# A graph network's dense row chain, cut into parts that the edge stages carry

**Profile.** How to read it: one execution, slowest core, us unless ns; L and a number is a source line. 1 busy time by engine, 2 the same in 40 slices (tenths; PEclk the granted TensorE clock), 3 DMA queues, 4 the chain that set the end, 5 groups by cost and what they waited for, 6 DMA issues and landing times. The chain is left out here.

```text
span 4437.5 us, 54781 instructions
## 1 busy us (share of the span) xinstructions
PE 2908.7 (66%) x13218; PEld 2095.1 (47%) x13218; DVE 2588.8 (58%) x7447; ACT 1853.7 (42%) x4985; POOL 2531.6 (57%) x2608
## 2 busy tenths in 40 slices
PE   3555547888888888856566547875453333994695
PEld 2333324666666666634333324553443332984453
DVE  5555545666666666657666656885444664005884
ACT  0000005555555555536555553332443554331485
POOL 5777753444444444414355547885776875772376
PEclk9777777888887888868777768897666565675555
DMA  3444432222222222226545554332554554551342
GB/s 98 111 113 108 114 93 70 84 85 85 83 84 81 83 86 83 84 68 185 148 113 156 159 149 117 107 109 79 154 162 128 158 150 123 156 162 40 114 150 76
DMA packets 748530, 500.12 MB, mean 113 GB/s; under 512 B 52376, under 2 KB 705665, under 8 KB 748228
## 3 DMA queue, kind: packets, MB, share of 16 engines
q1 hardware_dynamic: 689926, 435.12, 33.8%
q0 software_dynamic: 51200, 49.58, 4.9%
q10 hardware_dynamic: 7200, 13.14, 1.0%
HBM read 330.24 MB, written 210.09 MB: 122 GB/s over the span
## 5 line engine op out<-in xcount | busy, mean ns | idle before, releaser
L1141 POOL TENSOR_TENSOR dense_u<-dense_x,c_b_p 125x1024 f32<-125x1024 f32 x100 | 235.0, 2350 | 695.5 <-DMA dense_x<-in_x 695.5
L1234 PE MATMUL dense_psO<-row_out,dense_x1T 128*125 128x130 f32 x1600 | 377.9, 324 | 16.2 <-DVE dense_out L1345 12.2
L1996 PE MATMUL conv_psA<-c_L_gnn_W,conv_agg 128*128 128x128 f32 x800 | 186.9, 428 | 301.9 <-DVE conv_agg L2044 301.9
L1235 PE MATMUL dense_psO<-hidden_out,dense_hT 128*125 128x130 f32 x1600 | 363.9, 315 | 0.0
L1234 PEld LDWEIGHTS dense_psO<-row_out,dense_x1T 128*125 128x125 f32 x1600 | 308.8, 233 | 99.7 <-issue 97.2
L366 DVE TENSOR_SCALAR h_hot_w<-h_row_nof,h_partsf 128x1024 bf16<-128x1024 int16 x400 | 175.4, 492 | 256.8 <-PE h_ps L412 256.4
L1996 PEld LDWEIGHTS conv_psA<-c_L_gnn_W,conv_agg 128*128 128x128 f32 x800 | 173.6, 329 | 315.7 <-DVE conv_agg L2044 315.7
L1372 POOL DMA_INDIRECT found<-node_table,src_ix x200 | 289.7, 1449 | 53.5 <-issue 46.8
L2443 POOL DMA_INDIRECT out<-b_out,out_ix x200 | 199.4, 997 | 184.3 <-ACT b_out L2432 124.0
L1235 PEld LDWEIGHTS dense_psO<-hidden_out,dense_hT 128*125 128x125 f32 x1600 | 296.8, 230 | 0.0
L557 POOL DMA_INDIRECT l_src<-d,found x200 | 248.1, 1241 | 70.5 <-issue 54.9
(11 more groups left out here) (376 smaller groups left out, 8108.4 us busy)
## 6 DMA issues: line engine op xcount, KB each, us to landing
dense_x<-in_x SPq DMA_DIRECT2D x100, 500.0 KB
out<-dense_out SPq DMA_DIRECT2D x100, 500.0 KB
s<-chain_s_x SPq DMA_DIRECT2D x75, 512.0 KB, 4.5
b_x<-d SPq DMA_DIRECT2D x100, 256.0 KB, 3.0
h_dst<-in_dst_ext ACTq DMA_DIRECT2D x50, 256.5 KB
s<-h_rows SPq DMA_DIRECT2D x50, 256.0 KB
d<-h_rows SPq DMA_DIRECT2D x50, 256.0 KB
b_src<-s SPq DMA_DIRECT2D x50, 256.0 KB
```

Of the source, the lines that this page charges most:

```text
L1141: pool.tensor_tensor(self.u[:, b], self.x[:, b], self.k.c["b_p"][0:self.P, 0:D].unsqueeze(1).to_broadcast([self.P, UT, D]), ALU.add).then_ ...
L1234: pe.matmul(self.tile(b, t), self.x1T[:, b, h, at:at + P], self.k.row_out[:], start=(t == lo), stop=False, skip_group_check=True)
L1235: last = pe.matmul(self.tile(b, t), self.hT[:, b, h, at:at + P], self.k.hidden_out[:], start=False, stop=(t == hi - 1), skip_group_check=True)
L1996: last = pe.matmul(psA[j][:, at], agg[:, j, at], c[weight][:], start=True, stop=True, skip_group_check=True)
```

**Starting point.**

| what | value |
|---|---|
| median of 3 runs | 4414.64 us |
| profiled execution, its own time | 4439.24 us |
| its span in the trace | 4437.5 us |
| TensorE matmul busy | 2908.7 us, 66% |
| VectorE busy | 2588.8 us, 58% |
| ScalarE busy | 1853.7 us, 42% |
| GpSimd busy | 2531.6 us, 57% |
| granted TensorE clock, mean | 0.741 |

**Reference program.**

```python
# layer 0: attention with softmax over the edges of a target
agg = segment_sum(v[src] * alpha[:, None], dst); x = ln(x + relu(agg @ Wp.T + bp + h))
# layer 1: edge network and two-layer perceptron
m = relu(concat([h[src], h[dst]]) @ W_edge + b_edge)
rst = (1 + eps) * h + segment_sum(m, dst);      x = ln(x + relu(rst @ W1 + b1) @ W2 + b2)
# layer 2: two graph convolutions, each with a residual
agg = segment_sum((h * out_norm)[src] * w, dst) * in_norm; h = h + relu(agg @ W + b)
# layer 3: attention with 8 heads, elu
x = ln(x + elu(segment_sum(score * (x @ kernel)[src], dst) + bias))
```

**Change tried.** The dense pass and the chain over the sources are no stages any more. One object, ChainRows, holds both: 25 units of sources and then 100 dense units, cut into 10 parts per unit, a unit's work lying 32 parts deep. Every edge stage calls it in each of its turns for a fixed number of parts (11, 5, 9, 8, 9 and 6), on every engine, half of them at each of two places. It has four PSUM banks (two for turned and hidden rows, two for row products) and copies the row products to SBUF, where the square, the gain and the last addition are done; the edge stages have the other four. The gathers of the node table move from the dense pass into the first attention sum. The edge network applies the mean-free weights and divides by a root mean square, with the square on ScalarE; the convolutions take the norm of the target into the edge's scale and add their bias by a product on TensorE. All turns are unrolled, and constants are 128 columns wide. The last softmax uses two banks and turns its terms in four steps.

```diff
+SOURCE_FROM = 0
+HOST_SUM0, HOST_MLP, HOST_CONV1, HOST_CONV2, HOST_TERMS, HOST_SUM3 = 11, 5, 9, 8, 9, 6
...
-        dense_pass(k)
         softmax0(k)
+        k.rows = ChainRows(k, lasting, ctx)
         attention0_sum(k)
-        chain_pass(k, "chain_s", D, k.tiles, k.s[0], None)
         edge_mlp(k)
         convolution(k, "conv1", k.s[2], k.d[2], None, "L2_gnn_W1", "b_conv1", k.dh)
...
+    PARTS = 10
+    GROUPS = ((0, 3), (3, 6), (6, 8))
+    AHEAD = 14
+    LENGTH = 32
...
+        self.psT = [ctx.enter_context(k.nc.psum_tensor(f"rows_psT{h}", [D, CH], F32)) for h in (0, 1)]
+        self.psZ = [ctx.enter_context(k.nc.psum_tensor(f"rows_psZ{n}", [D, CH], F32)) for n in (0, 1)]
...
+    def unit(self, n, offset):
+
+        u, rest = divmod(n - offset, self.PARTS)
+        return u if rest == 0 and 0 <= u < self.units else None
...
+    def scalar(self, act, count):
+        s, m, k = self.s, self.small, self.k
+        for n in self.span("scalar", count):
+            for g, (lo, hi) in enumerate(self.GROUPS):
+                u = self.unit(n, 11 + g)
+                if u is not None:
+                    P, b = self.height(u), u % 2
+                    if u > 1 and g == 0:
+                        act.wait_ge(s["stored_out"][b], 16 * (u // 2))
+                    act.wait_ge(s["z_ready"], 3 * u + g + 1)
...
+                act.wait_ge(s["gain_ready"], u + 1)
+                if self.is_source(u):
+                    act.wait_ge(s["x2_ready"], self.sources_before(u) + 1)
+                for t in range(UT):
+                    last = act.activation(self.z[0:P, b, t, 0:D], self.z[0:P, b, t, 0:D], ACT.Copy, scale=m["gain"][0:P, b, t:t + 1])
+                last.then_inc(s["scaled_ready"], 1)
...
+                u = self.unit(n, 10 + g)
+                if u is not None:
+                    P = self.height(u)
+                    pe.wait_ge(s["hT_ready"], 2 * u + 2)
+                    if g == 2:
+                        pe.wait_ge(s["z_kept"], 3 * u + 1)
+                    elif u > 1:
+                        pe.wait_ge(s["out_ready"], 3 * (u - 2) + (2 if g == 0 else 3))
+                    for t in range(lo, hi):
+                        h, at = t // (UT // 2), (t % (UT // 2)) * P
+                        tile = self.psZ[g % 2][0:P, (t - lo) * (D + 2):(t - lo + 1) * (D + 2)]
+                        pe.matmul(tile, self.x1T[:, h, at:at + P], k.row_out[:], start=(t == lo), stop=False, skip_group_check=True)
+                        last = pe.matmul(tile, self.hT[:, h, at:at + P], k.hidden_out[:], start=False, stop=(t == hi - 1), skip_group_check=True)
+                    last.then_inc(s["z_ready"], 1)
+            for g, (lo, hi) in enumerate(self.GROUPS):
+                u = self.unit(n, 23 + g)
+                if u is not None:
+                    P = self.height(u)
+                    pe.wait_ge(s["mixT_kept"], u + 1)
+                    if g == 2:
+                        pe.wait_ge(s["out_ready"], 3 * u + 1)
+                    else:
+                        pe.wait_ge(s["z_kept"], min(3 * (u + 1) + (2 if g == 0 else 3), 3 * self.units))
+                    pe.matmul(self.psZ[(g + 1) % 2][0:P, 0:(hi - lo) * D], self.mixT[:, 0:P], k.mix[:, lo * D:hi * D],
+                              start=True, stop=True, skip_group_check=True).then_inc(s["rest_ready"], 1)
+            u = self.unit(n, 6)
+            if u is not None:
...
+            u = self.unit(n, 6)
+            if u is not None:
+                P = self.height(u)
+                pe.wait_ge(s["x1_ready"], u + 1)
+                if u > 0:
+                    pe.wait_ge(s["hT_ready"], 2 * u)
+                if u > 1:
...
+                rows.gpsimd(pool, HOST_SUM0 // 2)
+                first = per_turn * front_turns.pop(0)
+                for n in range(first, min(first + per_turn, k.tiles)):
+                    pool.indirect_dma_start(out=k.found[:, n], out_offset=None, in_=k.table,
+                                            in_offset=bass.IndirectOffsetOnAxis(ap=k.src_ix[:, n:n + 1], axis=0),
+                                            bounds_check=k.table_a * TABLE_W - 1, oob_is_err=False).then_inc(s["found"], 16)
+                rows.gpsimd(pool, HOST_SUM0 - HOST_SUM0 // 2)
...
+                rows.scalar(act, HOST_SUM0 // 2)
                 for b in (0, 1):
                     if gathering:
                         weigh(gathering, b)
+                rows.scalar(act, HOST_SUM0 - HOST_SUM0 // 2)
...
+                rows.tensor(pe, HOST_MLP // 2)
+                for b in (0, 1):
+                    if back:
+                        pe.wait_ge(s["hT_ready"], back.at(b))
                         pe.wait_ge(s["biased_ready"], back.at(b))
                         for t in range(T):
                             at = slice(t * D, (t + 1) * D)
-                            pe.matmul(psO[j][:, at], biased[:, j, at], c["identity"][:], start=(t == 0), stop=False, skip_group_check=True)
-                        pe.wait_ge(s["hT_ready"], back.at(b))
+                            pe.matmul(psY[b][:, at], biased[:, b, at], c["identity"][:], start=(t == 0), stop=False, skip_group_check=True)
+                            last = pe.matmul(psY[b][:, at], hT[:, b, at], k.hidden_out[:, 0:D], start=False, stop=(t == T - 1), skip_group_check=True)
+                        last.then_inc(s["z_ready"], 1)
...
+                        wait_count(pe, s["h_ready"], back.n(b) - 1)
+                        pe.matmul(psA[b][:], c["ones"][0:1, :], c[bias][0:1, :].unsqueeze(1).to_broadcast([1, T, D]), start=True, stop=False, skip_group_check=True)
                         pe.wait_ge(s["sum_ready"], back.at(b))
                         for t in range(T):
                             at = slice(t * D, (t + 1) * D)
-                            last = pe.matmul(psA[j][:, at], agg[:, j, at], c[weight][:], start=True, stop=True, skip_group_check=True)
+                            last = pe.matmul(psA[b][:, at], agg[:, j, at], c[weight][:], start=False, stop=(t == T - 1), skip_group_check=True)
                         last.then_inc(s["product_ready"], 1)
...
-                        dve.wait_ge(s["scaled_ready"], back.at(b))
-                        dve.tensor_tensor(flat(u, j), flat(scaled, j), c[bias][:], ALU.add).then_inc(s["u_ready"], 1)
```

More of the change, by code:

```diff
@@ L127, in gnn_kernel @@
         convolution(k, "conv2", k.sh, k.dh, k.d[2], "L2_gnn_W2", "b_conv2", k.d[3])
-        attention3_terms(k)
-        softmax3(k)
+        k.alpha3 = sb("alpha3", [D, k.tiles, HEADS])
+        with ExitStack() as inner:
+            k.terms3 = inner.enter_context(nc.sbuf_tensor("terms3", [D, 2, HEADS, k.tiles], F32))
+            attention3_terms(k)
+            softmax3(k)
         attention3_sum(k)
@@ L1761, in turn @@
                         gather(gathering, b)
[L1762 to L1765 removed]
+                rows.gpsimd(pool, HOST_MLP)
             for b in (0, 1):
@@ L1831, in _ @@
-            turns(act, pairs, turn)
+                for b in (0, 1):
+                    if back:
+                        act.wait_ge(s["hidden_ready"], back.at(b))
+                        act.activation(hT[:, b], psY[b][:], ACT.Relu, bias=c["b_1"][:, 0:1]).then_inc(s["hT_ready"], 1)
+                rows.scalar(act, HOST_MLP // 2)
+                for b in (0, 1):
+                    if back:
+                        act.wait_ge(s["z_ready"], back.at(b))
+                        wait_count(act, s["x2_ready"], turn_of(back) - 1)
+                        act.activation(flat(z, b), psY[b][:], ACT.Copy).then_inc(s["z_kept"], 1)
@@ L1924, in turn @@
                     if gathering:
-                        hold_count(sp, s, s[used], gathering.before().at(b))
+                        wait_count(sp, s["t_ready" if ends else "h_ready"], gathering.before().at(b))
                         load_dst(gathering, b)
@@ L1936, in _ @@
                 load_dst(Pair(0, 0), b)
[L1937 removed]
+            unrolled_turns(pairs, turn)
             for j in range(BUFS):
@@ L1949, in turn @@
                         gather(gathering, b)
-                for b in (0, 1):
-                    if back and ends:
-                        j = back.buf(b)
-                        rstd(pool, s, k, D, mv[:, j], var_eps[:, j], r[:, j], back.n(b))
+                rows.gpsimd(pool, host)
             for b in (0, 1):
@@ L1960, in turn @@
             def turn(loading, gathering, front, back, older):
-                if front:
-                    for b in (0, 1):
-                        j = front.buf(b)
+                if older and ends:
+                    act.wait_ge(s["moments_ready"], turn_of(older))
+                    act.activation(both(older, sd), both(older, mv)[:, :, :, 1], ACT.Sqrt, bias=k.eps_ln[:, 0:1]).then_inc(s["root_ready"], 1)
+                rows.scalar(act, host // 2)
+                for b in (0, 1):
+                    if front:
+                        j, n = front.buf(b), front.n(b)
@@ L1977, in turn @@
```

(17 more changed lines are left out.)

1404 lines of the change are left out of this document (536 added, 868 removed).

**Estimate beforehand.** The prediction took TensorE to bound the merged stages: 2600 us of work at 85% busy gives 3060 us, plus 790 us for the graph stage, softmaxes and ends makes 3850 us, range 3560 to 4230.

**After the run.** New time over old: 1.0886, so slower.

The changed kernel takes 4809.04 us against 4411.59 us before (medians of four runs each): the ratio is 1.0886, 95% interval 1.0828 to 1.0944, so it is slower by almost 9%. The profiled execution has a span of 4803.7 us.

What follows compares the result with a forecast made beforehand.

Steps and rivals of the forecast that it cites:

- all stay under TensorE, which therefore bounds the merged stages: Merged edge stages: VectorE about 2040 us and ScalarE about 2200 us stay below TensorE's near 2600 us, taken as 85% busy.
- A term of the sum: TensorE's work in the merged stages: 1350 us for 125 units, 2555 with the edge stages, near 2600 with bias products.
- A source unit: Row chain: the 25 source units go the same cheap way as dense units instead of 18 us each.
- The floor of the prediction: Merged stages with parts hardly overlapping: 125 units of 12.8 us beside 1913 us would still end at 4300 us.
- The overlap, the point of the forecast: Edge stages: the work of 1735 us of removed stages goes into their gaps, TensorE being busy only 1205 of 1913 us.
- two scalings per unit on ScalarE: Row chain: ScalarE gets a second scaling of eight tiles per unit, 2.4 us like the first.
- the parts would wait for each other across the engines: Merged stages: a part often waits for the part before it on another engine, so TensorE is taken as 85% busy.
- The slow side: TensorE's clock in the merged stages: if denser work were granted only 0.50, 3840 + 790 = 4630 us; slower overall had chance 0.07.

**Why the prediction was wrong.**

The prediction was 3850 us, faster; the kernel came out at 4809.04 us, slower by 8.9% (8.3 to 9.4).

**The step that failed first** is "all stay under TensorE, which therefore bounds the merged stages", with TensorE taken as 85% busy as in the dense pass. TensorE was busy 71% of the six merged stages (2860 of 4015 us), ScalarE 53%, VectorE 50%, GpSimd 41%. Nothing is full. The 84% of the old dense pass belonged to its own order of instructions, with three units in flight and eight banks, and didn't carry over to the new one.

**A term of the sum was too small as well.** The forecast gave TensorE 2600 us: 1350 for 125 units of rows, 1205 for the edge stages and some 45 for the bias products. Run apart, the rows kept it busy 1485 us, and the edge stages 1420. The two convolutions alone went from 265 to 461 us, which is nearly all bias products (184 us of busy time there, 151 us in the merged kernel). At 85% busy this term would have added 306 us; the busy share costs the rest, some 650 us.

**The main cause of the measured time** is that the new row chain, by itself, is slower than the two stages that it replaces. With all its parts run in one stage of their own and nothing laced in, it took 2123 us, where dense pass and source chain had taken 1735: 388 us more, against a difference of 366 us between the two kernels' spans. The edge stages without rows took 1923 us, against 1913 before, so they neither cost nor gave anything as a sum; the first attention sum lost 104 us, with the gathers of the node table moved into it, and the second convolution gained 77. A dense unit takes 16.7 us instead of 12.8. A source unit, which the forecast put at the price of a dense one, still takes 17.5 us (438 us for 25) against 18 before.

**The floor of the prediction fell with it.** It said that even without overlap 125 units of 12.8 us would end at 4300 us. The 12.8 was measured on the old pass; in the new one 125 units take 2123 us and not 1600.

**Why the unit takes 16.7 us.** TensorE is busy 12.0 us of it and ScalarE 10.6. The trace of the separate stage shows a chain of operations, each waiting for the one before it on another engine, that closes on itself after 16.8 us: scaling, transpose, copy, hidden product, relu, row products, copy, square, sum, root, next scaling. A part follows the part before it on another engine at a distance of one, and each engine runs the steps of up to four units in one fixed order, so a late step of one unit holds the first step of the next. The trace and the busy times show order and dependence; no engine is full. More banks were no cure in the one order in which they were tried: with eight banks in place of four a reordered stage took 2278 instead of 2299 us. Eight banks under the change's own order, more buffers in SBUF, and a chain without the extra copy of the row products were not tried, so how much of the 3.9 us each of them costs is open. "Perfetto Trace Analysis", Matmuls, of the Trainium skill advises to rotate independent groups through different banks so that their evacuation overlaps; no gain of size came from it here (21 us of 2299); TensorE's largest wait in the dense units of that stage was for ScalarE's copy of the transposed x1, 561 us in 98 waits. No run that got faster proves the chain: two reorderings, with a unit's first steps three and five parts earlier, took the next scaling out from behind the root, and gave 17.8 and 18.0 us per unit; their traces show other closed paths through the same in-order engines. What order would bring the unit back to 12.8 us stays open.

**The overlap, the point of the forecast, was nearly nil.** Rows alone plus bare edge stages make 4046 us; laced, that is with the row parts run inside the turns of the edge stages, they take 4015. The forecast took the gaps of the edge stages (TensorE busy 1205 of 1913 us) as room for the rows. Little of it was usable as the parts were placed. In the first convolution a unit added 14.8 us and in the second 13.9, less than its 16.7 us alone; in the last sum it added 26.5 us (13 units, 623 us instead of 278). There the rows hold up the edge work: ScalarE waits 157 us in 46 waits for TensorE's product, against 16 us in 9 without rows. The first four stages gain some 160 us and the last two lose some 150. The cause inside the last sum was not isolated by a run. How one chain waits behind the other is seen in the timeline of the changed kernel in its first convolution (start us, duration, engine, line):

```profile
2416.32 2.43 ACT L943 ACTIVATE rows_x<-rows_t,rows_r 125x128 f32<-125x128 f32 x8
2416.45 2.65 DVE L1693 TENSOR_TENSOR_SCAN conv_agg<-same_dst,conv_agg,conv_psS 128x512 f32<-128x512 bf16 x2
...
2417.78 2.08 PE L1634 MATMUL conv_psA<-c_L_gnn_W,conv_agg 128*128 128x128 f32 x8 [2.05 <-DVE conv_agg L1693]
...
2424.94 1.93 PE L1016 MATMUL rows_psT<-c_identity,rows_x 125*128 125x125 f32 x8
```

ScalarE has the next unit's x1 ready at 2418.75. TensorE takes it up at 2424.94, 6.2 us later, since the convolution's own products for two chunks stand ahead of it, and those had waited until 2417.78 for VectorE's scan. In the separate stage the same transpose followed the scaling within 0.1 us. Two runs put sizes to this. With GpSimd's row parts moved ahead of its gathers the kernel took 4677.89 us (ratio 1.0571 instead of 1.0886), 141 us less in the four stages concerned: their gathers had been waiting for loads that SyncE issues behind waits for the row parts, and the row chain's bias addition stood behind the gathers. With the convolutions' bias products left out, the two stages took 100 us less, although TensorE had been idle for 286 us there; its busy time fell by 204 us. An order of the convolutions in which ScalarE's weighing and VectorE's scans come earlier, but VectorE's residual additions later, was slower, 4900.85 us. What the switches cost by themselves, and what could be had from the turns' order, is open.

**What held.** The work was counted rightly in kind: two scalings per unit on ScalarE, 2.4 us each (305 us of busy time for 1000 of the second), 2115 us of ScalarE and 2009 us of VectorE where 2200 and 2040 had been forecast. That the parts would wait for each other across the engines was said too; the forecast priced it at 15% of the time.

**The slow side.** The forecast named the clock, granted at 0.50, with 4630 us. The granted clock was 0.63 to 0.87 in these stages, so that case didn't come; but the clock has a part in the longer unit. A dense unit of the separate stage keeps TensorE busy 12.0 us at 0.74, one of the old pass 10.8 us at 0.81: the products of these numbers are 8.9 and 8.7, so the work is the same and the clock lower. In the closed chain the transpose (1.93 us) and the hidden product (3.70 us) ran at 0.50; from the same matmuls at 1.00 I estimate that this is about 2.6 of the 16.8 us. The old pass had its slow stretches too, and even without the 2.6 us the chain is longer than 12.8 us. What came true is a slow side that wasn't named, a longer unit with hardly any overlap.

**What to carry to other kernels.**

Before two stages are laced together, cost the new chain by itself: one run with the rows in a stage of their own would have shown 2123 us against 1735 before any lacing. Idle time of an engine in a stage need not be room for other work: here both sides were chains of waits through in-order engines, and their times came near to adding (4015 us against 4046). Then the order of the instructions on every engine and in the DMA issuing queue decides, not the sum of busy times. Cost each host stage by itself, too: a unit of rows cost between 13.9 and 26.5 us by the stage that carried it. In this hand-made order, with distances of one part, there was more than one chain of nearly the same length: taking a link out of the visible one exposed the next, and a count of the links on one path was no forecast.

**What the hardware showed that I had not expected.**

- A product with a contraction of one row (1 x 128 by 1 x 512) was no cheaper on TensorE than a full one: 585 ns at the shortest, as the 128 x 500 hidden product (582 ns), and 845 ns on average in the convolutions, 151 us for 100 bias products of two matmuls each.
- A chain with stalls was paid on TensorE twice, by the idle time and by the clock: the 500-column hidden product takes 994 ns on average in the separate stage of rows and 710 in the old dense pass, at the same work; in the unit shown of the separate stage it ran at a granted clock of 0.50, and in the old pass part of them ran at 1.00.
